# Moving a masked copy from VectorE to ScalarE, joining two-head decay products, and placing GpSimd work inside a substitution

### What is the reference?

```python
def step(S, inp):
    q_t, k_t, v_t, a_t, b_t = inp
    kS = einsum('bhd,bhdv->bhv', k_t, S)
    kkS = einsum('bhd,bhv->bhdv', k_t, kS)
    S = a_t * (S - b_t * kkS) + einsum('bhd,bhv->bhdv', k_t, v_t)
    o_t = einsum('bhdv,bhd->bhv', S, q_t)
# q, k, v: causal convolution of 4 taps + silu of x @ W.T; q, k l2-normed
# a = exp(-exp(A_log) * softplus(x @ Wa.T + dt_bias)); b = 2 * sigmoid(x @ Wb.T)
# o: rms-normed, then @ Wo.T
x = x + L0_attn(layernorm(x)); x = x + layernorm(x) @ sign(W).T
x = x + L1_attn(layernorm(x)); x = x + L1_ffn(layernorm(x))   # causal attention; top 2 of 8 experts
```

### Which lines change?

1. `am` handles both heads in one instruction of 1024 columns (was two of 512). For this the PSUM banks are renumbered so that the two heads' Gram products lie in the two halves of one pair.
2. `inv_w0`, one VectorE multiplication of 512 columns by a mask, becomes two ScalarE copies of 256 columns with a scale for each partition, placed behind `u2` in ScalarE's list. VectorE's transpose `inv_x1` waits for them.
3. `scaled(n + 1)` stands inside the substitution, at k = 11, in every slot, and a layer norm's power at k = 9 (was before the substitution). The slots with such a norm are s = 15, 21, 23, 29, 35, 37 and 40.
4. Semaphores are merged or renumbered to match.

```diff
-        bank = [D2[i // 2][:, 512 * (i % 2):512 * (i % 2) + 512] for i in range(4)]
+        bank = [D2[i % 2][:, 512 * (i // 2):512 * (i // 2) + 512] for i in range(4)]
...
+            def inv_w0(n):
+                e.wait_ge(s_iy, 2 * n + 1)
+                if n:
+                    e.wait_ge(s_yfd, n)
+                e.activation(YP[:, :, 0:32], Y0[:, :, :], ACT.Copy, scale=even32)
+                e.activation(YP[:, :, 32:64], Y0[:, :, :], ACT.Copy, scale=odd32).then_inc(s_w0, 1)
...
                 if has_j: u2(j)
+                if has_i: inv_w0(i)
                 more(s, 7)
...
-            def am(n, i):
-                part, hh = i // 2, i % 2
+            def am(n, part):
...
-                G = bank[(3, 1)[hh]]
-                E = ER[q % 5][:, 256 * hh:256 * hh + 256]
+                G = D2[1][:, :].rearrange("p (h c) -> p h c", h=GH)
+                E = ER[q % 5]
                 if part < 2:
-                    ins = e.tensor_tensor(AM[:, hh, part, :].rearrange("p (c n) -> p c n", c=3)[:, 0:3:2, :],
-                                          G[:, :].rearrange("p (k t) -> p k t", k=2), E.unsqueeze(1).to_broadcast([128, 2, 256]), ALU.mult)
+                    ins = e.tensor_tensor(AM[:, :, part, :].rearrange("p h (c n) -> p h c n", c=3)[:, :, 0:3:2, :],
+                                          G.rearrange("p h (k t) -> p h k t", k=2),
+                                          E.rearrange("p (h t) -> p h t", h=GH).unsqueeze(2).to_broadcast([128, GH, 2, 256]), ALU.mult)
...
-            def inv_w0(n):
-                e.wait_ge(s_iy, 2 * n + 1)
-                if n:
-                    e.wait_ge(s_yfd, n)
-                    e.wait_ge(s_yfc, 2 * n)
-                e.tensor_tensor(YP[:, :, :].rearrange("p j (y t) -> p j y t", y=2), Y0[:, :, :].unsqueeze(2).to_broadcast([128, NJ, 2, 32]),
-                                mask32.rearrange("p (y t) -> p y t", y=2).unsqueeze(1).to_broadcast([128, NJ, 2, 32]), ALU.mult).then_inc(s_i0, 1)
...
             def inv_x1(n):
-                e.wait_ge(s_i0, 3 * n + 3)
+                e.wait_ge(s_w0, n + 1)
                 e.transpose(XP[:, :, :], YP[:, :, :]).then_inc(s_ix, 1)
...
-            def substitute(n, late):
+            def substitute(n, key):
...
                 for k in range(14, 0, -1):
-                    if late and k == 11:
+                    if k == 11 and n + 1 < NN:
                         scaled(n + 1)
+                    if k == 9 and key is not None:
+                        norm(key)
...
-                late = (g + 1) % NG == 0 and g + 1 < NN
-                if g + 1 < NN and not late: scaled(g + 1)
...
-                if gap(s + 1, "norm") is not None:
-                    norm(gap(s + 1, "norm"))
-                if g < NN: substitute(g, late)
+                if g < NN: substitute(g, gap(s + 1, "norm"))
+                elif gap(s + 1, "norm") is not None: norm(gap(s + 1, "norm"))
```

More of the change, by code:

```diff
@@ L82, in program @@
         PP0 = sb("PP0", [128, NJ, 32])
-        bmask = sb("bmask", [128, 98])
-        mask16, mask32, odd16, even16 = bmask[:, 0:32], bmask[:, 32:96], bmask[:, 96:97], bmask[:, 97:98]
+        bmask = sb("bmask", [128, 36])
+        mask16, (odd16, even16, odd32, even32) = bmask[:, 0:32], (bmask[:, 32 + k:33 + k] for k in range(4))
         idle = sb("idle", [128, 512], BF16)
@@ L165, in program @@
         IW = [PPf[:, 312 + NS * i:312 + NS * i + NS].bitcast(U32) for i in range(2)]
-        (l_x, l_id, l_wq, l_cv, l_wab, l_gate, l_mask, l_wo) = (
-            sem(f"l_{n}") for n in ("x", "id", "wq", "cv", "wab", "gate", "mask", "wo"))
+        (l_x, l_id, l_wq, l_cv, l_wab, l_mask, l_wo) = (
+            sem(f"l_{n}") for n in ("x", "id", "wq", "cv", "wab", "mask", "wo"))
         l_aw, l_zero, l_rep = sem("l_aw"), sem("l_zero"), [sem(f"l_rep{q}") for q in range(NP)]
         s_out = sem("s_out")
-        s_set, s_zero, s_gexp = sem("s_set"), sem("s_zero"), sem("s_gexp")
+        s_set, s_zero, s_once = sem("s_set"), sem("s_zero"), sem("s_once")
         s_nst, s_nvar, s_nrs, s_nxn, s_ntr, s_nxT = (
@@ L192, in program @@
             sem(f"s_{n}") for n in ("bi", "su", "i0", "iy", "ix", "ia", "ip", "ib", "ic", "in", "id", "yfd", "yfo", "yfc"))
+        s_w0 = sem("s_w0")
         s_bo = [sem(f"s_bo{a}") for a in range(4)]
@@ L197, in program @@
             sem(f"s_{n}") for n in ("o", "ot", "ms", "mt", "r1", "r2", "wo", "x"))
-        s_sgn, s_sgp, s_sgx = sem("s_sgn"), sem("s_sgp"), sem("s_sgx")
+        s_sgp, s_sgx = sem("s_sgp"), sem("s_sgx")
         s_one = sem("s_one")
@@ L432, in _ @@
             e.dma_start(wab[:, :], wab_d).then_inc(l_wab, 16)
-            e.dma_start(gate[:, 0:4], gate_d).then_inc(l_gate, 16)
+            e.dma_start(gate[:, 0:4], gate_d).then_inc(l_wab, 16)
             e.dma_start(sel[:, :], sel_d).then_inc(l_wab, 16)
@@ L465, in exponents @@
                     if q >= 5:
-                        e.wait_ge(s_am, 2 * (q - 4))
+                        e.wait_ge(s_am, q - 4)
                     elif q >= 3:
@@ L490, in blocks @@
             def blocks(n, new):
-                e.wait_ge(s_am, 6 * n + 6)
+                e.wait_ge(s_am, 3 * n + 3)
                 if n:
@@ L498, in blocks @@
                 if n:
-                    e.wait_ge(s_i0, 3 * n - 2)
+                    e.wait_ge(s_i0, 2 * n - 1)
                 for a in range(4):
@@ L528, in replicate @@
                     elif q == 1:
-                        e.wait_ge(s_am, 6 * NN)
+                        e.wait_ge(s_am, 3 * NN)
                         e.wait_ge(s_gk, 3 * NN)
@@ L660, in kproj @@
                     else:
-                        e.wait_ge(s_am, 6 * g + 5)
+                        e.wait_ge(s_am, 3 * g + 3)
                 elif t >= 2:
@@ L725, in gram @@
                 if n or i:
-                    e.wait_ge(s_am, 6 * n + 2 * i)
+                    e.wait_ge(s_am, 3 * n + i)
                 for b, s0, o, w in spans(i):
@@ L732, in gram @@
                             moved = KQ[hp:hp + 64, m, b, 1, s0:256] if k else KT2[hp:hp + 64, n % 2, b, s0:256]
-                            ins = e.matmul(bank[(3, 1)[hh]][:, part], KQ[hp:hp + 64, m, b, 0, s0:s0 + 128], moved, start=True, stop=True)
+                            ins = e.matmul(bank[2 * hh + 1][:, part], KQ[hp:hp + 64, m, b, 0, s0:s0 + 128], moved, start=True, stop=True)
                 ins.then_inc(s_gk, 1)
@@ L845, in out @@
                 else:
-                    e.wait_ge(s_am, 6 * (n + 2) + 6)
+                    e.wait_ge(s_am, 3 * (n + 2) + 3)
                     if n:
@@ L874, in wout @@
                 elif n < NN - 3:
-                    e.wait_ge(s_am, 6 * (n + 3) + 6)
+                    e.wait_ge(s_am, 3 * (n + 3) + 3)
                 else:
@@ L885, in signed_mm @@
                 if p == 0:
-                    e.wait_ge(s_sgn, 1)
+                    e.wait_ge(s_once, 2)
                 e.wait_ge(s_nxT, NI["sg", p] + 1)
@@ L903, in _ @@
                 if t == 1:
-                    e.wait_ge(l_wab, 32)
+                    e.wait_ge(l_wab, 48)
                     gates(0)
@@ L943, in unit @@
                 if r == 0 and q == 0:
-                    e.wait_ge(s_am, 6 * NN)
+                    e.wait_ge(s_am, 3 * NN)
                     if ch == 0:
                         e.wait_ge(s_vV, 2 * NN)
+                        e.wait_ge(s_vtap, 2 * NN)
+                        e.wait_ge(s_nxT, NI["at", 1] + 1)
+                    else:
                         e.wait_ge(s_x, 8 * (NN - 3))
-                    else:
-                        e.wait_ge(s_exp, 3 * NN)
-                        e.wait_ge(s_vtap, 2 * NN)
                 else:
@@ L1291, in _ @@
                 if t == 2:
-                    e.wait_ge(l_gate, 16)
-                    e.activation(gate[:, 4:5], gate[:, 0:1], ACT.Exp).then_inc(s_gexp, 1)
+                    e.wait_ge(l_wab, 48)
+                    e.activation(gate[:, 4:5], gate[:, 0:1], ACT.Exp).then_inc(s_once, 1)
                 if t == NK0 - 1:
@@ L1309, in _ @@
             e.wait_ge(l_wo, 32)
-            e.activation(sgn[:, :], sgn[:, :], ACT.Sign).then_inc(s_sgn, 1)
+            e.activation(sgn[:, :], sgn[:, :], ACT.Sign).then_inc(s_once, 1)
             e.wait_ge(s_zero, 4)
@@ L1562, in lengths2 @@
                 e.scalar_tensor_tensor(gn, gn, gate[:, 3:4], gc, ALU.mult, ALU.add).then_inc(s_gs, 1)
-            def am(n, i):
-                part, hh = i // 2, i % 2
+            def am(n, part):
                 q = 3 * n + part
                 AM = AMt[:, n % 3]
-                if i == 0 and n >= 3:
+                if part == 0 and n >= 3:
                     e.wait_ge(s_o, 2 * (n - 3) + 2)
@@ L1571, in am @@
                 e.wait_ge(s_gk, q + 1)
-                G = bank[(3, 1)[hh]]
-                E = ER[q % 5][:, 256 * hh:256 * hh + 256]
+                G = D2[1][:, :].rearrange("p (h c) -> p h c", h=GH)
+                E = ER[q % 5]
```

(27 more changed lines are left out.)

### Where does the old version spend its time?

How to read it: one execution, slowest core, us unless ns; L and a number is a source line. 1 busy time by engine, 2 the same in 40 slices (tenths; PEclk the granted TensorE clock), 3 DMA queues, 4 the chain that set the end, 5 groups by cost and what they waited for, 6 DMA issues and landing times. The chain is left out here.

```text
span 1274.6 us, 35409 instructions
## 1 busy us (share of the span) xinstructions
PE 1101.3 (86%) x13760; PEld 781.6 (61%) x13760; DVE 915.9 (72%) x1850; ACT 803.3 (63%) x1483; POOL 597.4 (47%) x1216
## 2 busy tenths in 40 slices
PE   5768899999999999999999889886878877898991
PEld 1113576776776676677677677775534433698990
DVE  5866789998899998899976877874467577352232
ACT  4766888888988888988865767742333433332330
POOL 2334466666576766667646665553010104004304
PEclk9888899999999999999988999997697777898996
DMA  7012222222222222222222221311010102488982
GB/s 246 1 54 59 57 69 55 54 72 53 55 71 54 54 71 56 53 73 53 54 59 70 59 74 50 72 30 27 8 22 13 28 8 88 158 286 284 331 296 55
DMA packets 131655, 106.23 MB, mean 83 GB/s; under 512 B 60112, under 2 KB 119376, under 8 KB 131232
## 3 DMA queue, kind: packets, MB, share of 16 engines
q1 hardware_dynamic: 129440, 99.76, 27.6%
q0 software_dynamic: 2048, 4.20, 1.0%
HBM read 84.06 MB, written 15.73 MB: 78 GB/s over the span
## 5 line engine op out<-in xcount | busy, mean ns | idle before, releaser
L1965 POOL TENSOR_TENSOR SU<-SU 128x14 f32<-128x14 f32 (+6 forms) x448 | 157.2, 351 | 34.9
L1969 POOL TENSOR_TENSOR SU<-SU 128x14 f32<-128x14 f32 (+6 forms) x448 | 153.5, 343 | 35.1
L1505 DVE SCALAR_TENSOR_TENSOR vc<-vy,conv,vc 128x512 f32<-128x512 f32 x192 | 152.1, 792 | 14.2 <-ACT vc L1192 13.8
L1505 DVE SCALAR_TENSOR_TENSOR kc<-ky,conv,kc 128x512 f32<-128x512 f32 x162 | 126.5, 807 | 9.9 <-ACT kc L1166 8.9
L2051 POOL TENSOR_TENSOR RR<-RR,nh 128x8 f32<-128x8 f32 x32 | 65.2, 2037 | 131.7 <-DVE RR L1647 131.6
L1851 DVE TENSOR_TENSOR vy<-bank,vc 128x512 f32<-128x512 f32 x46 | 31.8, 692 | 97.6 <-PE bank L1050 89.8
L733 PE MATMUL pair<-SM,KQ 64*128 64x128 f32 (+1 forms) x512 | 75.3, 371 | 16.4 <-DVE AM L1575 13.4
L1941 POOL TENSOR_TENSOR st<-st,nh 128x4 f32<-128x4 f32 x16 | 19.0, 1186 | 124.5 <-DVE st L1481 115.9
L697 PE MATMUL pair<-xnT,WQ 128*128 128x512 f32 x128 | 73.7, 659 | 0.2 <-DVE SM L1524 0.2
L1808 DVE TENSOR_REDUCE SM<-pair 128x4 f32<-128x1024 f32 x32 | 39.1, 1223 | 47.9 <-PE pair L965 47.8
L665 PE MATMUL pair<-xnT,WQ 128*128 128x512 f32 x128 | 70.8, 638 | 1.5 <-ACT xnT L1154 0.8
(11 more groups left out here) (314 smaller groups left out, 3174.6 us busy)
## 6 DMA issues: line engine op xcount, KB each, us to landing
AM<-in_wex_dram SPq DMA_DIRECT2D x32, 768.0 KB, 5.8
SM<-dscr SPq DMA_DIRECT2D x58, 256.0 KB, 3.7
V<-in_wex_dram SPq DMA_DIRECT2D x14, 768.0 KB, 6.2
et<-dscr SPq DMA_DIRECT2D x38, 256.0 KB, 3.7
SM<-fscr SPq DMA_DIRECT2D x64, 128.0 KB, 2.9
scratch<-AM SPq DMA_DIRECT2D x128, 48.0 KB, 1.8
SU<-scratch SPq DMA_DIRECT2D x256, 15.5 KB
xs<-idle SPq DMA_DIRECT2D x2, 1472.0 KB, 9.2
```

The lines of the kernel that those rows point to most:

```text
L1505: e.scalar_tensor_tensor(c, y[:, :, k:k + 256], conv[:, ct, k:k + 1], c, ALU.mult, ALU.add).then_inc(s_c, 1)
L1965: e.tensor_tensor(tmp[:, 0:k, 0:15 - k], sub[:, 0:k, k:k + 1].to_broadcast([128, k, 15 - k]), sub[:, k:k + 1, k + 1:16].to_broadcast([128, ...
L1969: e.tensor_tensor(sub[:, 0:k, k + 1:16], sub[:, 0:k, k + 1:16], tmp[:, 0:k, 0:15 - k], ALU.subtract).then_inc(s_su, 1)
```

### How fast was the old version?

| | us |
|---|---|
| median of three, lowest, highest | 1278.12, 1268.97, 1278.35 |
| profiled execution, and its span | 1276.4, 1274.6 |
| TensorE / VectorE / ScalarE / GpSimd busy, whole span | 1101.3 / 915.9 / 803.3 / 597.4 |
| the same from 300 to 450 us (granted clock 1.00) | 144.94 / 140.19 / 129.44 / 98.93 |
| the same from 600 to 700 us (granted clock 0.93) | 91.77 / 77.94 / 70.88 / 59.90 |
| TensorE waits for decay products (L733 for L1575), 300 to 500 us | 4.1, weight loads 6.0 |
| ScalarE waits at L1283 for TensorE L853, 300 to 500 us | 17.9 in 8 waits |
| GpSimd waits for the substitution's blocks from DMA, 300 to 500 us | 25.3 in 9 waits |
| scaled keys on GpSimd, L1977, mean of one | 1.53 |
| power of a layer norm on GpSimd, L1941, mean of one | 1.186 |
| transpose of YP to XP on VectorE, L1619, mean of one | 0.712 |

### Did it help?

The edit cost 2.1% of the run time.

The changed kernel takes 1303.3 us (median of ten runs, 1298.99 to 1306.13) against 1277.6 for the kernel before. The ratio is 1.0206 (95% interval 1.0182 to 1.023), so it is slower by about 26 us. The profiled execution took 1301.63 us, with a span of 1299.8 us.

A forecast was written before the change was run, and what follows sets the result against it. The first layer's 32 slots, about 24.3 us each and closing through loops between engines, were taken to set the time. 1278 + 12 (copy) + 5 (power) = 1295, shaded to 1292 us, range 1262 to 1318.

The forecast's parts named there:

- The copy: First layer's slots: masked copy leaves VectorE (0.69 us), ScalarE makes it later; net loss 0.3 to 0.6 us a slot, +12 us.
- The joined products: VectorE's decay products in the first layer's slots: joining the halves saves perhaps 0.2 us a slot over three parts.
- The power and the keys: GpSimd's substitution: keys fit; the power at k=9 stalls VectorE about 4 us in seven slots, +5 us in all.
- just fits: GpSimd's substitution: scaled keys add 1.5 us to a chain with about 1.5 us in hand, so no loss booked.
- later slack takes back most: Seven norm slots: most of VectorE's stall of about 4 us is recovered later, leaving 0.5 to 1 us each.

### Why the direction and the range held, and where the terms were off

The forecast was 1292 us, from 1262 to 1318, and slower by over 1% as the likeliest; measured were 1303.3 us and +2.06%.

**Main cause.** Two new waits of VectorE make most of the loss: at the transpose of the 32-blocks for the copy that ScalarE now makes (51.3 us in 30 waits), and at the layer norm's scaling for the power that GpSimd now does in the middle of its substitution (8.3 us in 6). With the copy back on VectorE and the power back ahead of the substitution, and the rest of the change kept, the kernel took 1280.54 us, ratio 1.0055 instead of 1.0206: 19 of 26 us. Either put back alone gave only 4 or 5 us, not clear of none, though in the traces the stretch of the 32 substitutions shrank by 11.2 us (power), 9.3 us (copy) and 24.8 us (both). The remaining 7 us are the scaled keys inside the substitution, less what the joined products gain: with the joined products alone the kernel stood 6 us below the kernel before, and the keys on top of them cost 13.

**The copy: the mechanism held, and its size nearly.** The forecast was that VectorE saves 0.69 us and waits longer than that, since ScalarE reaches the copy only behind the drain of its second product, and that the drain behind the freed TensorE bank slips about 1 us. The trace has it so: in one slot VectorE waited 2.26 us, and the time from the one drain to the other grew from 5.02 to 5.97 us. The forecast booked +12 us for it, net of the joined products. The copy alone measured +13 us (1.0105), the joined products alone -6 (0.9955), so the net is nearer +8 (13.4 less 5.7); put on top of joined products and keys, the copy added 15. That it is the hand-over, and not ScalarE's time, is shown by a run with 0.88 us a slot of ScalarE copies that nobody waits for: 1.0024, with an interval that holds 1. ScalarE's table loads stayed as many (32, 31 and 4 at the three places that have most).

The Trainium skill, in "Perfetto Trace Analysis" under "Optimizing Scalar/DVE Operations", says that if VectorE is saturated, offloading some work to ScalarE may make sense. Here it did not: in the kernel before, from 300 to 450 us, VectorE was busy 140.19 us of 150 and ScalarE 129.44, and the offload alone cost 1.05%, since the work's next reader was VectorE itself. The measurement decides. The same section says that larger operations can improve throughput if the engine is saturated. The joined products agree: 1.22 us for 1024 columns against 1.28 for the two halves, and 0.45% in the whole.

**The joined products: right.** 0.2 us a slot was the forecast, at most 6.4 us over 32 slots; alone they gained 6 us.

**The power and the keys: the step that failed.** The forecast gave the keys nothing ("just fits") and the power a stall of VectorE of about 4 us in each of seven norm slots, of which later slack would take back most, leaving 0.5 to 1 us, so +5 us in all. For the power alone the +5 came (1.0043), but partly by luck: VectorE's stall was 1.0 us and not 4. Power and keys together, with nothing else changed, took 1304.86 us, +30 (1.0235). There VectorE waited 2.4 us a time from 130 to 800 us, and the seven norm slots grew by 16.1 us, 2.3 us each: what VectorE lost in a norm slot stayed lost, so "later slack takes back most" failed. Nor can the two be booked apart: alone they cost 5 and 6 us, together 30. The keys make the power start 1.1 to 1.7 us later just where VectorE already stands, and with the longer stall TensorE's clock came down: in three norm slots the granted clock fell to 0.50 for part of ten microseconds (mean 0.83), where with the power alone it stayed at 1.00. In the changed kernel that happens once, from 600 to 610 us, in a norm slot that grew by 4.1 us; with the power put back it does not, and the slot grew by 1.3.

**The keys "just fit": booked at nothing, and wrong.** In the timeline they fit: the substitution that began at 338.45 us ended at 352.61, 1.45 us ahead of VectorE's transpose of its result at 354.06. Still the keys cost 6 us on the kernel before (1.0049) and 13 on top of the joined products. Part of it stands at the very start: from the first substitution to the second there are 25.2 to 26.3 us in the traces of all six kernels with the keys inside in every slot, and 20.1 to 22.5 in the five others. Which wait carries it was not found.

**Luck.** The range held although keys and power together, forecast as 5 us, measured 30 when moved alone, because the parts do not add: 13 for the copy, less 6 for the joined products, plus 30 would be 37, and 26 came.

**What stays open.** Why the keys cost 6 us in one kernel and 13 in another, and why the single removals gave so little outside the slots. Also, the 30 us of power and keys together are more than the 16.7 us by which the profiled execution was longer. It was the fastest of its five, and its mean granted clock (0.917) was higher than in the other four (0.908 to 0.915), so more of the falls of TensorE's clock in those four may make the difference; they have no trace.

### What carries over to other kernels?

Where the engine that reads a result is the one that gave the work away, ask not what each engine saves but when the new maker reaches that point of its own list: a 0.69 us operation that ran at once became a wait of 1.7 us on average for two of 0.5 us. An engine's idle time before a transfer (GpSimd: 84.3 us in 28 waits) was the right place for small work that others want early; moving it into the long chain behind the transfer made it late for its reader, and two such moves in one chain can cost more than their sum. Read also TensorE's granted clock in the slots that grew: with these two moves alone, three of them had it at 0.50 for a while. When a change has several parts, run each alone and also the change with each taken out: here single removals gave 4 and 5 us and the double one 19, and two parts that cost 5 and 6 us alone cost 30 together.

### What was not expected of the hardware?

TensorE's granted clock fell around two waits of about a microsecond each. With power and keys moved and nothing else, TensorE waited 0.97 us for the scaled X until 443.34 us and 1.31 us for the decay product until 446.77, and from 447 to 449 the granted clock was 0.50; the Gram products there took 1.22 us instead of 0.70. With the power alone, in the same slot, it waited 1.31 us for the decay product but not for the scaled X, and the clock stayed at 1.00.

The scaled keys on GpSimd, one instruction of the same shape, took 1.84 us at 420.85 us in the kernel before and 1.27 and 1.26 us at 340.46 and 440.96 us in the changed kernel; the power took 1.33 us on average in its seven places ahead of the substitution and 1.01 at k = 9. What VectorE does beside them may decide it, but no run here isolates that. The Trainium skill says in "Perfetto Trace Analysis", under "Per-engine timelines", that a GpSimd instruction's span in the profile is unreliable and is better timed from start to start. Here the two agree: from the keys' start at 440.96 to the next step's at 442.19 it is 1.23 us.
